# A GRU of 200 steps on eight cores: the step's elementwise chain in two parts of 32 sequences

## The chip, the cores and the metric

The kernel runs on the 8 cores of one Trainium2 chip, one launch, the same program on each core over its own 64 of 512 sequences. The time is the device time in microseconds (us) of the slowest core. The engines are named as the profile names them: PE (TensorE, matrix products; PEld are its weight loads), ACT (ScalarE), DVE (VectorE), POOL (GpSimd) and SP (SyncE, queue of transfers).

## What is computed

```python
x = emb[item_seq]; mask = item_seq != 0           # item_seq [512, 200], emb [12500, 128]
def step(h, inp):                                 # 200 steps, h [512, 128]
    x_t, m_t = inp
    mx = x_t @ W + b_i                            # W, U [128, 3*128]
    mh = h @ U + b_r
    z = sigmoid(mx[:, :D] + mh[:, :D])
    r = sigmoid(mx[:, D:2*D] + mh[:, D:2*D])
    hh = tanh(mx[:, 2*D:] + r * mh[:, 2*D:])
    h_new = z * h + (1.0 - z) * hh
    return where(m_t, h_new, h)
softmax(h_last @ Wout + bout)                     # [512, 100]
```

Item numbers beyond the table are clipped to its last row.

## The kernel before

Every matrix is held turned: the 128 features lie on the partitions, the 64 sequences of a core on the columns. A step is thus a chain of operations on 128x64 tiles, 200 times in a row. Everything is fp32 except masks and warm-up operands.

**Ahead of the chain.** A tile is 128 gathered rows, that is two steps of 64 sequences. POOL gathers 100 of them with indirect transfers (L227), tile q being released by the scan of step 2q - 10 (`gather_after`, L223 to L227). A group is two tiles, four steps. PE turns the tiles (`turn`, L242), ACT copies the turned group to SBUF (`copy_group`, L343), and PE adds the projections of x for reset, z and candidate (`project`, L259) into the PSUM banks of the next group, while the present one runs. The r and the candidate banks are seeded with their biases by ACT copies (L371, L373) first; the z bank is opened by a matmul that adds a huge number where an item is masked, so that z becomes 1 there (`open_banks`, L248), and z's bias is an operand of its sigmoid. One such piece follows each step in PE's queue, by the step's number modulo 4: 0 opens z, 1 to 3 project, and 2 and 3 also turn a tile each of the group after.

**The step t** (the loops at L312, L357 and L407). Three engines work by semaphores, each in its own program order.

- PE: U_r·(z·h) into the r bank (`keep_share`) when zh is there; then `new_share`: -U_r·nzc into the r bank, which completes r's sum; with the new h, U_c·h into the candidate bank (the state share), then U_z·h into the z bank. All are issued as two column halves of 64 (L263, L265).
- ACT: r = sigmoid (L360), written to the odd columns of `gated`; z = sigmoid with bias (L362); tanh (L365); then a copy for the next group.
- DVE: a scan over 128 columns (L412) which with a zero and an r in turn gives x's share + r · state share in each odd column; it waits for two increments, the r sigmoid's and the state share's; then zh = z·h (L420), nzc = (z - 1)·tanh (L423), h = zh - nzc (L428).

The scan writes to bank 6, not in place, and its semaphore `s_pre` releases the tanh and every other step a gather.

Of the kernel before, what the change touches and what calls it, by code (L numbers as in the profile page):

```python
# [25 lines left out]
P = 128  # L26
# [5 lines left out]
WARM_FIRST = 18  # L32
WARM_SECOND = 14
WARM_GAP = 3
PINNED = 1.0e30


def gru(nc: bass.Bass, items, emb, W, U, b_both, Wout, bout, out):
# [15 lines left out]
    with ExitStack() as ctx:  # L54
# [47 lines left out]
        scanned = bank[6][:, 0:2 * SEQS]  # L102
        cand = scanned[:, 1::2]
# [12 lines left out]
        def r_seed():  # L116
            return biases[:, R_BIAS:R_BIAS + 1].to_broadcast([P, COLS])

# [14 lines left out]
        def cand_h_step(t):  # L133
            return cand_step(t)[:, 0::2]

# [24 lines left out]
        s_seed_head = sem("first_groups_seeded")  # L160
        s_seed = sem("later_groups_seeded")
# [6 lines left out]
        s_r_and_share = sem("r_and_state_share_ready")  # L168
# [36 lines left out]
        def _(pool):  # L205
# [25 lines left out]
        def _(pe):  # L231
# [13 lines left out]
            def open_banks(g):  # L245

                for q in range(g * GROUP_TILES, (g + 1) * GROUP_TILES):
                    pe.matmul(group_cols(z_bank, g)[:, tile_cols(q)], masked[:, q:q + 1].to_broadcast([P, P]),  # L248
                              pins[:, :], start=q % GROUP_TILES == 0, stop=False, skip_group_check=True)

            def project(cols, g, n):

                pe.wait_ge(s_xT, g + 1)
                seeds = {1: 1, 2: 2}.get(n, 0)
                if seeds and g < 2:
                    pe.wait_ge(s_seed_head, 2 * g + seeds)
                elif seeds:
                    pe.wait_ge(s_seed, 2 * (g - 2) + seeds)
# [31 lines left out]
            write_banks(r_bank, 1)  # L290
            write_banks(c_bank, 2).then_inc(s_written, 1)
# [13 lines left out]
            for q in range(GROUP_TILES, 2 * GROUP_TILES):  # L305
                turn(q)
# [3 lines left out]
            for t in range(STEPS):  # L310
# [5 lines left out]
                if g < GROUPS:  # L316
                    if t % GROUP == 0:
                        open_banks(g)
                    else:
                        cols, n = ((group_cols(r_bank, g), 1), (group_cols(z_bank, g), 0),  # L320
                                   (cand_x_group(g), 2))[t % GROUP - 1]
                        project(cols, g, n)
                else:
                    keep_warm(WARM_GAP)
                if g + 1 < GROUPS and t % GROUP >= GROUP - GROUP_TILES:
                    turn((g + 1) * GROUP_TILES + t % GROUP - (GROUP - GROUP_TILES))
# [3 lines left out]
            pe.wait_ge(s_tanh, STEPS)  # L330
# [138 lines left out]
```

## Time and profile before

| | us |
|---|---|
| median of 3 runs (343.86 to 344.51) | 343.99 |
| the profiled execution | 342.77 |
| its span on the slowest core, core 1 | 341.0 |
| core spans, die 0 (cores 0 to 3) | 339.9 to 341.0 |
| core spans, die 1 (cores 4 to 7) | 338.4 to 339.5 |

The span of core 1 holds 301.4 us of PE, 214.3 of DVE and 201.1 of ACT, and the granted clock is between 0.996 and 1.000 on every core. The profile has one line for each kind of instruction with its count, its time and the idle time before it; the timeline has them in order. Start times are counted from the first instruction of the core. Matmuls are pipelined, so that PE's busy time is no work done at its peak, and the ends of matmuls are modelled.

### The profile page before, as it was taken

How to read it: one execution, taken by the hardware profiler on the slowest of the kernel's cores; microseconds unless marked ns; L12 is line 12 of the kernel's file. 1: busy time of each engine (PE TensorE's matmuls, PEld its weight loads, DVE VectorE, ACT ScalarE, POOL GpSimd, SP SyncE). 2: the span in 40 equal slices, each digit the busy share in tenths (PEclk: the TensorE clock that was granted, in tenths of full speed). 3: DMA queues.
4: the chain of work that ended last, by engine and by line, in shares of the span. 5: the costliest groups of instructions: out<-in, count | busy, mean ns of one | idle time of the engine just before them, and what ended most of it. 6: DMA issues, size and time to landing. Idle time of an engine off the chain costs nothing.

```text
span 341.0 us, 9885 instructions; the slowest of 8 cores (338.4 to 341.0 us)
## 1 busy us (share of the span) xinstructions
PE 301.4 (88%) x3738; PEld 206.3 (60%) x3738; DVE 214.3 (63%) x814; ACT 201.1 (59%) x755; POOL 95.8 (28%) x110
## 2 busy tenths in 40 slices
PE   8788998998998999899899899899899989989994
PEld 6556566666665666566656666566566656666652
DVE  1366666666666666666666666666666666666664
ACT  3356656656656656665665665665665666566554
POOL 5323232232332322323323223233232232332200
PEclk9999999999999999999999999999999999999999
DMA  4100000001000010000000000000000101000000
GB/s 82 30 23 19 25 17 23 26 17 27 25 17 25 17 25 24 18 25 25 18 23 17 26 26 15 25 25 18 25 16 25 26 17 25 24 19 25 17 0 6
DMA packets 4192, 7.77 MB, mean 23 GB/s; under 512 B 2288, under 2 KB 2544, under 8 KB 4144
## 3 DMA queue, kind: packets, MB, share of 16 engines
q0 software_dynamic: 3200, 6.56, 7.3%
q1 hardware_dynamic: 800, 0.57, 0.9%
q8 instruction: 30, 0.49, 0.6%
q14 instruction: 18, 0.15, 0.2%
q10 hardware_dynamic: 144, 0.00, 0.0%
HBM read 7.10 MB, written 0.03 MB: 21 GB/s over the span
## 4 chain that ended last, share of the span: by engine, by line
PE 84%; ACT 6%; issue 5%; DVE 4%; ACTq 0%
PE bank L263 48%; PE bank L259 27%; ACT z L362 5%; DVE zh L420 4%; PE bank L265 4%; PE bank L242 3%; PE bank L235 2%; PE bank L285 0%; ACT L376 0%; DVE bank L412 0%; ACTq L54 0%; DVE ones L381 0%; DVE probs L435 0%; ACT gated L360 0%; PE bank L248 0%
## 5 line engine op out<-in xcount | busy, mean ns | idle before, releaser
L227 POOL DMA_INDIRECT x<-emb,row x100 | 94.5, 945 | 223.3 <-DVE bank L412 220.1
L412 DVE TENSOR_TENSOR_SCAN bank<-gated,bank 128x128 f32<-128x128 f32 x200 | 85.7, 428 | 94.0 <-ACT gated L360 94.0
L259 PE MATMUL bank<-xT,W_sb 128*128 128x256 f32 x300 | 104.3, 430 | 0.5 <-issue 0.5
L360 ACT ACTIVATE gated<-bank 128x64 f32<-128x64 f32 x200 | 46.0, 230 | 86.4 <-PE bank L265 85.4
L263 PE MATMUL bank<-zh,U_sb 128*64 128x64 f32 x398 | 65.4, 246 | 33.7 <-DVE zh L420 23.3
L263 PEld LDWEIGHTS bank<-zh,U_sb 128*64 128x64 f32 x398 | 38.0, 134 | 93.4 <-DVE zh L420 49.2
L263 PE MATMUL bank<-h,U_sb 128*64 128x64 f32 x796 | 88.6, 234 | 0.0
L265 PE MATMUL bank<-h,U_sb 128*64 128x64 f32 x796 | 88.6, 234 | 0.0
L362 ACT ACTIVATE z<-bank,biases 128x64 f32<-128x64 f32 x200 | 62.8, 314 | 41.2 <-PE bank L265 23.9
L263 PEld LDWEIGHTS bank<-h,U_sb 128*64 128x64 f32 x796 | 61.1, 136 | 12.2
L265 PE MATMUL bank<-zh,U_sb 128*64 128x64 f32 x398 | 65.4, 246 | 0.0
L265 PE MATMUL bank<-nzc,minus_U 128*64 128x64 f32 x398 | 62.8, 240 | 0.0
L263 PE MATMUL bank<-nzc,minus_U 128*64 128x64 f32 x398 | 62.8, 240 | 0.0
L265 PEld LDWEIGHTS bank<-h,U_sb 128*64 128x64 f32 x796 | 61.1, 136 | 0.0
L420 DVE TENSOR_TENSOR zh<-z,h 128x64 f32<-128x64 f32 x200 | 45.0, 225 | 17.9 <-issue 1.4
L259 PEld LDWEIGHTS bank<-xT,W_sb 128*128 128x128 f32 x300 | 44.8, 188 | 10.7 <-issue 0.7
L428 DVE TENSOR_TENSOR h<-zh,nzc 128x64 f32<-128x64 f32 x200 | 44.9, 225 | 6.8
L423 DVE SCALAR_TENSOR_TENSOR nzc<-z,bank 128x64 f32<-128x64 f32 x200 | 44.0, 220 | 1.9
L365 ACT ACTIVATE bank<-bank 128x64 f32<-128x64 f32 x200 | 41.8, 209 | 3.6
L263 PEld LDWEIGHTS bank<-nzc,minus_U 128*64 128x64 f32 x398 | 38.0, 134 | 4.4
L265 PEld LDWEIGHTS bank<-nzc,minus_U 128*64 128x64 f32 x398 | 38.0, 134 | 0.0
L265 PEld LDWEIGHTS bank<-zh,U_sb 128*64 128x64 f32 x398 | 38.0, 134 | 0.0
(46 smaller groups left out, 152.0 us busy)
## 6 DMA issues: line engine op xcount, KB each, us to landing
x<-emb,row POOLq DMA_INDIRECT x100, 2.6
W_sb<-W SPq DMA_DIRECT2D x1, 192.0 KB
U_sb<-U SPq DMA_DIRECT2D x1, 192.0 KB
items_sb<-items SPq DMA_DIRECT2D x1, 50.0 KB, 2.3
Wout_sb<-Wout SPq DMA_DIRECT2D x1, 50.0 KB
bout_sb<-bout SPq DMA_DIRECT2D x1, 50.0 KB
probs_out<-probs SPq DMA_DIRECT2D x1, 25.0 KB, 1.8
both<-b_both ACTq DMA_DIRECT2D x1, 3.0 KB, 2.5
```

The costliest lines, as they stand in the source:

```text
L227: pool.indirect_dma_start(x[:, q, :], None, emb, bass.IndirectOffsetOnAxis(row[:, q:q + 1], 0)).then_inc(s_x[q % GATHERS], 16)
L242: pe.matmul(turned[:, tile_cols(q)], x[:, q, :], ident[:, :], start=True, stop=True, is_transpose=True, skip_group_check=True).then_inc(s_ ...
L259: return pe.matmul(cols, gate(W_sb, n), xT[g % 2][:, :], start=False, stop=False, skip_group_check=True)
L263: pe.matmul(out[0:P // 2, :], weights[:, 0:P // 2], moving, start=start, stop=stop, tile_position=(0, 0), skip_group_check=True)
L265: return pe.matmul(out[P // 2:P, :], weights[:, P // 2:P], moving, start=start, stop=stop, tile_position=(0, P // 2), skip_group_check=True)
L360: act.activation(r, step_cols(r_bank, t), ACT.Sigmoid).then_inc(s_r_and_share, 1)
L362: act.activation(z[:, :], step_cols(z_bank, t), ACT.Sigmoid, bias=biases[:, Z_BIAS:Z_BIAS + 1]).then_inc(s_z, 1)
L365: act.activation(cand, cand, ACT.Tanh).then_inc(s_tanh, 1)
L412: dve.tensor_tensor_scan(scanned, gated[:, :], cand_step(t), 0.0, ALU.mult, ALU.add).then_inc(s_pre, 1)
L420: dve.tensor_tensor(zh[:, :], z[:, :], h[:, :], ALU.mult).then_inc(s_zh, 1)
L423: dve.scalar_tensor_tensor(out=nzc[:, :], in0=z[:, :], scalar=1.0, in1=cand, op0=ALU.subtract, op1=ALU.mult).then_inc(s_nzc, 1)
L428: dve.tensor_tensor(h[:, :], zh[:, :], nzc[:, :], ALU.subtract).then_inc(s_h, 1)
```

## The change

- z's bias goes into a seed as r's does: ACT copies it to the z bank (after step 1 modulo 4), and the sigmoid has no bias operand. `open_banks` no longer starts the bank but adds to it, after the projections of step 3 modulo 4.
- Both tiles of the next group are turned after step 0 modulo 4; the candidate's seed moves to step 2 and the order of z's and the candidate's pieces follows.
- The r sigmoid, scan, tanh, nzc and h are two instructions each, for sequences 0 to 31 and 32 to 63. The first scan writes to bank 6 and the second in place. z's sigmoid and zh stay whole, and PE waits for both parts of nzc and of h.
- A gather is released by the first scan of its step.
- Two warm-up matmuls become writes to the z banks.

```diff
-        scanned = bank[6][:, 0:2 * SEQS]
-        cand = scanned[:, 1::2]
+        scanned_first = bank[6][:, 0:SEQS]
+        HALF = SEQS // HALVES
...
+        def half(tensor, i):
+
+            return tensor[:, i * HALF:(i + 1) * HALF]
+
+        def pairs(tensor, i):
+
+            return tensor[:, i * 2 * HALF:(i + 1) * 2 * HALF]
+
+        def scanned(t, i):
+
+            return scanned_first if i == 0 else pairs(cand_step(t), 1)
+
+        def cand(t, i):
+            return scanned(t, i)[:, 1::2]
...
                 if q >= AT_ONCE:
-                    pool.wait_ge(s_pre, gather_after(q) + 1)
+                    pool.wait_ge(s_pre, HALVES * gather_after(q) + 1)
...
             def open_banks(g):
 
+                pe.wait_ge(s_z_seed, g + 1)
                 for q in range(g * GROUP_TILES, (g + 1) * GROUP_TILES):
                     pe.matmul(group_cols(z_bank, g)[:, tile_cols(q)], masked[:, q:q + 1].to_broadcast([P, P]),
-                              pins[:, :], start=q % GROUP_TILES == 0, stop=False, skip_group_check=True)
+                              pins[:, :], start=False, stop=False, skip_group_check=True)
...
-                pe.wait_ge(s_nzc, t)
+                pe.wait_ge(s_nzc, HALVES * t)
                 by_columns(step_cols(r_bank, t), minus_U[:, :], nzc[:, :], False, True).then_inc(s_reset, 1)
-                pe.wait_ge(s_h, t)
+                pe.wait_ge(s_h, HALVES * t)
...
             project(group_cols(z_bank, 0), 0, 0).then_inc(s_update, 1)
-            for q in range(GROUP_TILES, 2 * GROUP_TILES):
-                turn(q)
...
                     if t % GROUP == 0:
+                        for q in range(g * GROUP_TILES, (g + 1) * GROUP_TILES):
+                            turn(q)
+                    elif t % GROUP == 1:
+                        project(group_cols(r_bank, g), g, 1)
+                    elif t % GROUP == 2:
+                        project(group_cols(z_bank, g), g, 0)
+                    else:
+                        project(cand_x_group(g), g, 2)
                         open_banks(g)
...
-                act.activation(r, step_cols(r_bank, t), ACT.Sigmoid).then_inc(s_r_and_share, 1)
+                act.activation(half(r, 0), half(step_cols(r_bank, t), 0), ACT.Sigmoid).then_inc(s_r_and_share, 1)
+                act.activation(half(r, 1), half(step_cols(r_bank, t), 1), ACT.Sigmoid).then_inc(s_r_second, 1)
                 act.wait_ge(s_update, t + 1)
-                act.activation(z[:, :], step_cols(z_bank, t), ACT.Sigmoid,
-                               bias=biases[:, Z_BIAS:Z_BIAS + 1]).then_inc(s_z, 1)
-                act.wait_ge(s_pre, t + 1)
-                act.activation(cand, cand, ACT.Tanh).then_inc(s_tanh, 1)
+                act.activation(z[:, :], step_cols(z_bank, t), ACT.Sigmoid).then_inc(s_z, 1)
+                for i in range(HALVES):
+                    act.wait_ge(s_pre, HALVES * t + i + 1)
+                    act.activation(cand(t, i), cand(t, i), ACT.Tanh).then_inc(s_tanh, 1)
...
                 elif t % GROUP == 1 and 2 <= g < GROUPS:
-                    act.copy(cand_pairs(g), cand_seed()).then_inc(s_seed, 1)
+                    act.copy(group_cols(z_bank, g), z_seed()).then_inc(s_z_seed, 1)
+                elif t % GROUP == 2 and 2 <= g < GROUPS:
+                    act.copy(cand_pairs(g), cand_seed()).then_inc(s_cand_seed, 1)
...
                 dve.wait_ge(s_r_and_share, 2 * (t + 1))
-                dve.tensor_tensor_scan(scanned, gated[:, :], cand_step(t), 0.0, ALU.mult, ALU.add
-                                       ).then_inc(s_pre, 1)
+                dve.tensor_tensor_scan(scanned(t, 0), pairs(gated, 0), pairs(cand_step(t), 0), 0.0,
+                                       ALU.mult, ALU.add).then_inc(s_pre, 1)
+                dve.wait_ge(s_r_second, t + 1)
+                dve.tensor_tensor_scan(scanned(t, 1), pairs(gated, 1), pairs(cand_step(t), 1), 0.0,
+                                       ALU.mult, ALU.add).then_inc(s_pre, 1)
...
-                dve.wait_ge(s_tanh, t + 1)
-                dve.scalar_tensor_tensor(out=nzc[:, :], in0=z[:, :], scalar=1.0, in1=cand,
-                                         op0=ALU.subtract, op1=ALU.mult).then_inc(s_nzc, 1)
-
-                dve.wait_ge(s_nzc, t + 1)
+                for i in range(HALVES):
+                    dve.wait_ge(s_tanh, HALVES * t + i + 1)
+                    dve.scalar_tensor_tensor(out=half(nzc, i), in0=half(z, i), scalar=1.0, in1=cand(t, i),
+                                             op0=ALU.subtract, op1=ALU.mult).then_inc(s_nzc, 1)
+
                 dve.wait_ge(s_zh, t + 1)
-                dve.tensor_tensor(h[:, :], zh[:, :], nzc[:, :], ALU.subtract).then_inc(s_h, 1)
+                for i in range(HALVES):
+                    dve.wait_ge(s_nzc, HALVES * t + i + 1)
+                    dve.tensor_tensor(half(h, i), half(zh, i), half(nzc, i), ALU.subtract).then_inc(s_h, 1)
```

## Rows read from the trace of the kernel before

**Rows 1.** The page: busy us (share of the span) and instructions of each engine.
```profile
PE 301.4 (88%) x3738; PEld 206.3 (60%) x3738; DVE 214.3 (63%) x814; ACT 201.1 (59%) x755; POOL 95.8 (28%) x110
```

**Rows 2.** The page: the chain that ended last, by engine.
```profile
PE 84%; ACT 6%; issue 5%; DVE 4%; ACTq 0%
```

**Rows 3.** Instructions by line and shape: busy us, mean ns | idle before, releasers.
```profile
L412 DVE TENSOR_TENSOR_SCAN bank<-gated,bank 128x128 f32<-128x128 f32 x200 | 85.7, 428 | 94.0 <-ACT gated L360 94.0
...
L362 ACT ACTIVATE z<-bank,biases 128x64 f32<-128x64 f32 x200 | 62.8, 314 | 41.2 <-PE bank L265 23.9 <-PE bank L259 2.0
...
L360 ACT ACTIVATE gated<-bank 128x64 f32<-128x64 f32 x200 | 46.0, 230 | 86.4 <-PE bank L265 85.4 <-PE bank L259 1.0
L420 DVE TENSOR_TENSOR zh<-z,h 128x64 f32<-128x64 f32 x200 | 45.0, 225 | 17.9 <-issue 1.4 <-ACT z L362 0.8
L428 DVE TENSOR_TENSOR h<-zh,nzc 128x64 f32<-128x64 f32 x200 | 44.9, 225 | 6.8
...
L423 DVE SCALAR_TENSOR_TENSOR nzc<-z,bank 128x64 f32<-128x64 f32 x200 | 44.0, 220 | 1.9
L365 ACT ACTIVATE bank<-bank 128x64 f32<-128x64 f32 x200 | 41.8, 209 | 3.6
...
L371 ACT COPY bank<-biases 128x512 f32<-128x512 f32 x48 | 28.0, 584 | 0.0
```

**Rows 4.** Timeline of core 1, two steps at mid-run: start us, us, engine line.
```profile
162.06 0.43 DVE L412 TENSOR_TENSOR_SCAN bank<-gated,bank 128x128 f32<-128x128 f32 x1 [0.44 <-ACT gated L360]
162.17 0.31 ACT L362 ACTIVATE z<-bank,biases 128x64 f32<-128x64 f32 x1
...
162.52 0.23 DVE L420 TENSOR_TENSOR zh<-z,h 128x64 f32<-128x64 f32 x1
...
163.03 0.27 PE L263 MATMUL bank<-nzc,minus_U 128*64 128x64 f32 x1
...
163.25 0.94 POOL L227 DMA_INDIRECT x<-emb,row  x1 [2.30 <-DVE bank L412]
...
163.40 0.22 PE L263 MATMUL bank<-h,U_sb 128*64 128x64 f32 x1
...
163.42 0.23 ACT L360 ACTIVATE gated<-bank 128x64 f32<-128x64 f32 x1 [0.40 <-PE bank L265]
...
163.68 0.43 DVE L412 TENSOR_TENSOR_SCAN bank<-gated,bank 128x128 f32<-128x128 f32 x1 [0.44 <-ACT gated L360]
163.90 0.31 ACT L362 ACTIVATE z<-bank,biases 128x64 f32<-128x64 f32 x1 [0.25 <-PE bank L265]
164.14 0.21 ACT L365 ACTIVATE bank<-bank 128x64 f32<-128x64 f32 x1
164.25 0.23 DVE L420 TENSOR_TENSOR zh<-z,h 128x64 f32<-128x64 f32 x1
...
164.39 0.22 DVE L423 SCALAR_TENSOR_TENSOR nzc<-z,bank 128x64 f32<-128x64 f32 x1
```

**Rows 5.** Timeline of core 1, DVE ahead of the loop.
```profile
3.94 0.15 DVE L399 TENSOR_TENSOR biases<-both 128x2 f32<-128x2 f32 x1
4.01 0.15 DVE L400 COPY biases<-both 128x1 f32<-128x1 f32 x1
```

**Rows 6.** Waits of core 1: engine line <- releaser: us, times, longest.
```profile
ACT z L362 <- PE bank L265: 23.9, 94, 0.5
```

**Rows 7.** Waits of core 4, on the other die.
```profile
ACT z L362 <- PE bank L265: 0.6, 4, 0.2
```

**Rows 8.** Timeline of core 1, the step after the seventh gather's release.
```profile
16.09 0.94 POOL L227 DMA_INDIRECT x<-emb,row  x1 [4.69 <-DVE bank L412]
...
17.50 0.31 ACT L362 ACTIVATE z<-bank,biases 128x64 f32<-128x64 f32 x1 [0.52 <-PE bank L265]
```

**Rows 9.** Spans and clocks of the two dies.
```profile
die 0 (median of its cores): 340.4 us, clock 0.998
die 1 (median of its cores): 338.9 us, clock 0.998
```

More of the change, by code:

```diff
@@ L31 @@
 AT_ONCE = 6
-WARM_FIRST = 18
+WARM_FIRST = 16
 WARM_SECOND = 14
@@ L35 @@
 PINNED = 1.0e30
+HALVES = 2
 def gru(nc: bass.Bass, items, emb, W, U, b_both, Wout, bout, out):
@@ L100, in gru @@
         r_bank, z_bank, c_bank = bank[0:2], bank[2:4], bank[4:6]
-        scanned = bank[6][:, 0:2 * SEQS]
-        cand = scanned[:, 1::2]
+        scanned_first = bank[6][:, 0:SEQS]
+        HALF = SEQS // HALVES
+        assert SEQS == HALVES * HALF and HALVES == 2
         warm = bank[7][:, COLS:2 * COLS]
@@ L117, in r_seed, with z_seed @@
             return biases[:, R_BIAS:R_BIAS + 1].to_broadcast([P, COLS])
+        def z_seed():
+            return biases[:, Z_BIAS:Z_BIAS + 1].to_broadcast([P, COLS])
         def cand_seed():
@@ L159, in gru @@
         s_written = sem("gate_banks_written")
-        s_seed_head = sem("first_groups_seeded")
-        s_seed = sem("later_groups_seeded")
+        s_r_seed = sem("r_seeded")
+        s_cand_seed = sem("cand_seeded")
+        s_z_seed = sem("z_seeded")
         s_ones = sem("ones_ready")
@@ L167, in gru @@
         s_reset = sem("reset_summed")
-        s_r_and_share = sem("r_and_state_share_ready")
+        s_r_and_share = sem("first_half_r_and_state_share_ready")
+        s_r_second = sem("second_half_r_ready")
         s_update = sem("update_summed")
@@ L245, in open_banks @@
             def open_banks(g):
+                pe.wait_ge(s_z_seed, g + 1)
                 for q in range(g * GROUP_TILES, (g + 1) * GROUP_TILES):
                     pe.matmul(group_cols(z_bank, g)[:, tile_cols(q)], masked[:, q:q + 1].to_broadcast([P, P]),
-                              pins[:, :], start=q % GROUP_TILES == 0, stop=False, skip_group_check=True)
+                              pins[:, :], start=False, stop=False, skip_group_check=True)
             def project(cols, g, n):
                 pe.wait_ge(s_xT, g + 1)
[L254 to L258, printed above, removed]
+                pe.wait_ge((s_z_seed, s_r_seed, s_cand_seed)[n], g + 1)
                 return pe.matmul(cols, gate(W_sb, n), xT[g % 2][:, :], start=False, stop=False, skip_group_check=True)
@@ L290, in _ @@
             write_banks(r_bank, 1)
+            write_banks(z_bank, 1)
             write_banks(c_bank, 2).then_inc(s_written, 1)
@@ L317, in _ @@
                     if t % GROUP == 0:
+                        for q in range(g * GROUP_TILES, (g + 1) * GROUP_TILES):
[6 more added lines that the diff above has]
+                        project(cand_x_group(g), g, 2)
                         open_banks(g)
[L319 to L322, printed above, removed]
                 else:
                     keep_warm(WARM_GAP)
-                if g + 1 < GROUPS and t % GROUP >= GROUP - GROUP_TILES:
-                    turn((g + 1) * GROUP_TILES + t % GROUP - (GROUP - GROUP_TILES))
             pe.wait_ge(s_out_params, 32)
-            pe.wait_ge(s_tanh, STEPS)
-            pe.wait_ge(s_nzc, STEPS)
+            pe.wait_ge(s_tanh, HALVES * STEPS)
+            pe.wait_ge(s_nzc, HALVES * STEPS)
             pe.matmul(logits, ident[:, 0:SEQS], bout_sb[:, :], start=True, stop=False, skip_group_check=True)
-            pe.wait_ge(s_h, STEPS)
+            pe.wait_ge(s_h, HALVES * STEPS)
             pe.matmul(logits, h[:, :], Wout_sb[:, :], start=False, stop=True,
@@ L349, in _ @@
             for g in range(2):
[L350 to L351 removed]
+                act.copy(group_cols(r_bank, g), r_seed()).then_inc(s_r_seed, 1)
+                act.copy(cand_pairs(g), cand_seed()).then_inc(s_cand_seed, 1)
+                act.copy(group_cols(z_bank, g), z_seed()).then_inc(s_z_seed, 1)
             act.wait_ge(s_U, 16)
@@ L370, in _ @@
                 elif t % GROUP == 1 and 2 <= g < GROUPS:
-                    act.copy(cand_pairs(g), cand_seed()).then_inc(s_seed, 1)
+                    act.copy(group_cols(z_bank, g), z_seed()).then_inc(s_z_seed, 1)
+                elif t % GROUP == 2 and 2 <= g < GROUPS:
+                    act.copy(cand_pairs(g), cand_seed()).then_inc(s_cand_seed, 1)
                 elif t % GROUP == GROUP - 1 and g + 1 < GROUPS:
-                    act.copy(group_cols(r_bank, g + 1), r_seed()).then_inc(s_seed, 1)
+                    act.copy(group_cols(r_bank, g + 1), r_seed()).then_inc(s_r_seed, 1)
             act.wait_ge(s_top, 1)
```

4 lines of the change are left out of this document (1 added, 3 removed).

## Prediction, made before the changed kernel was run

> **What bounds the kernel now.** I read the busy shares first, then the chain, then the groups with their idle time, and at last the timeline of two steps. PE is busy for 88% of the span [rows 1] and holds 84% of the chain [rows 2], and yet it isn't the bound: a pipelined matmul counts as busy while it drains, and the gaps between PE's pieces are filled with work for the next group. The groups show it the other way round: DVE's scan sits idle for 94.0 us until r is there, and r's sigmoid for 85.4 us until PE's sum is there [rows 3]. Each waits for the one before. It is a ring of latencies, and the timeline gives its length: scan at 162.06 and at 163.68 [rows 4], 1.62 us a step, and 200 x 1.62 = 325 us of the 341. The reader should follow it from 163.03: first nzc matmul; r at 163.42; scan 163.68; tanh 164.14; nzc 164.39; and the next step's first nzc matmul 1.62 after the last, at 164.65 [rows 4]. Between the end of one and the start of the next lie 0.03 to 0.05 us. What isn't on this ring costs nothing: z's sigmoid, zh, h, ACT's copies and all of PE's filling.
>
> Two neighbours lie very near to it. The scan waits for the state share too: its last matmul begins at 163.40 and lasts 0.22, so to 163.62, and r ends at 163.65 [rows 4]; it has some 0.02 us to spare. And the z sum: z starts 0.11 after the scan's start at 162.17, but 0.22 after it at 163.90 [rows 4]. The later one is the step in which a gather runs on POOL (163.25, for 0.94). On core 1 ACT waited 94 times for z's sum, 23.9 us in all [rows 6]; on core 4 of the other die only 4 times [rows 7]. There are 94 gathers after the first six. So a gather makes the end of PE's z sum show 0.10 us late on die 0 and not on die 1. Before the change that hides: tanh and nzc come later still.
>
> **The change, on the ring.** Where two parts run, the path goes through the second, except for r, where it goes through the first.
> - r: 32 columns fewer. ACT's slope is (584 - 209)/(512 - 64) = 0.84 ns a column [rows 3], so -0.027 us. The second r starts about 0.11 later, ends at 0.32 and is wanted only by the second scan at 0.45 (times from r's start): hidden by 0.1.
> - Scans: a DVE instruction of two columns takes 0.15 [rows 5], the scan of 128 takes 0.428 [rows 3], so 2.15 ns a column, and a half scan takes 0.15 + 0.14 = 0.29. The next instruction can start ahead of the end: 4.01 follows 3.94 though that one lasts 0.15 [rows 5], an overlap of 0.08. So the second half scan ends 0.21 + 0.29 = 0.50 after the first's start: +0.07. No row shows two scans behind one another. The bounds are full overlap by that row, +0.07, and none, +0.15 with nothing saved; I take the first since the rows nearest to it are of the same engine.
> - tanh -0.027 by the same slope. nzc: (225 - 150)/62 = 1.2 ns a column at most [rows 3, 5], so -0.035.
> - Sum: -0.027 + 0.07 - 0.027 - 0.035 = -0.02, and with 0.005 for rounding of each kind, between -0.01 and -0.02. I take -0.015, times 200 = **-3.0 us**.
>
> **The change, beside the ring.** z without its bias is 0.314 - 0.230 = 0.08 shorter [rows 3], at no gain, as z isn't late. zh now waits for the second scan's issue: at 0.45 + 0.21 = 0.66 from r's start, where it was 0.72 (162.52 against the scan's 162.06, itself 0.26 behind r) [rows 4]. First nzc at 0.66 + 0.15 = 0.81, second at 0.98 when its tanh is done: DVE's queue has 0.06 to spare. h's parts follow; the first can't go before the second nzc is issued, and the second h is bound by the second nzc, so the state share comes 0.035 earlier against nzc's matmul, about as r does. The cover of both is thin: if a half instruction held DVE for 0.03 more, h and the share would set the scan's start, +0.02 a step, +4 us.
>
> ACT gets one more seed per group, 256 columns, 0.37 by slope; it stands behind the second tanh, where 0.58 for 512 columns fits already [rows 3] before the next r. PE loses a turn from steps 2 and 3 and gets the z opening in step 3; nothing waits there but zh's matmuls, due later than the filling's end. The seeds' semaphores that PE now waits for are set a step earlier at least, behind the same tanh; queued behind that wait is only the next step. Ahead of the loop two more seeds fall into ACT's wait for the first turned tiles. All nothing, each at most 0.1 us a group (5 us) if its cover were gone.
>
> **The gathers** are the term that decides. POOL starts 0.76 after the scan that released it (162.49 to 163.25), which is 0.17 ahead of the next r at 163.42 [rows 4]. After the change the first scan ends at 0.26 - 0.027 + 0.29 = 0.52 from r's start, where the whole one ended at 0.69. POOL is then at 0.52 + 0.76 = 1.28, with the next r at 1.61: 0.33 ahead of it. So everything PE does comes 0.16 later as the gather sees it. Counted from the gather's start, the z sum was due for ACT at +0.54 (0.37 behind r, as at 162.17) and came at +0.65 (163.90). The state share was due at +0.43 (163.68) and was punctual. In the changed kernel it is the **state share** that is due at 0.33 + 0.21 = +0.54, in the very place where z's sum was held until +0.65. z, now due at +0.67, gets out behind it. Was the delay z's own? The step of [rows 8] speaks for the place and not for z: there z waited 0.52, so r had ended at 16.98 and begun at 16.75, and z was due 0.37 behind that, at 17.12. The gather had started at 16.09: z was due at +1.03 and held until +1.41, another delay at another distance. If the delay goes by place, the first scan starts at +0.65 instead of +0.56: 0.085 a gather with the 0.02 to spare taken off. 92 gathers x 0.085 = +7.8 us. Two gathers of the start are of the kind of [rows 8]. There nzc came at 17.50 + 0.31 + 0.03 + 0.14 = 17.98 where 16.75 + 0.97 = 17.72 was due; held state shares would cost the whole delay, about 0.37 in place of 0.26 each: +0.2 us. This holds on die 0, which has the slowest cores [rows 9].
>
> The Trainium skill speaks against this term ("SBUF — State Buffer", section "Who interferes with whom": among the engines only the port pair of VectorE and GpSimd is contended, and TensorE and ScalarE never wait on anyone). By that rule a gather wouldn't touch PE's sums, and the rival below would hold. The 94 waits against 4 [rows 6, 7] don't agree with it as far as PE's completion is concerned.
>
> **Sum.** 342.77 - 3.0 + 7.8 + 0.2 = 347.8 for the profiled execution; the median of the runs is 1.2 above that execution, so 343.99 + 5.0 = **349.0**. Its own range is 346.5 (a delay shorter by 0.03) to 352 (DVE's queue adding to it).
>
> **Rivals.**
> - *The plain gain.* The delay is z's own, or falls beside the state share. For: in both places seen it was z's sum that was late, and the sums beside it were on time; both explanations give the same rows. Then 343.99 - 3.0 = **341.0**, 339.5 to 342.5. It decides against my forecast if the share is less than 0.02 late.
> - *Part of it:* the share is held for 0.03 to 0.04 only, since the first scan ends sooner or later than I have it by 0.04. 92 x 0.035 = 3.2, so **344**.
> - *No overlap of the scans.* The second scan starts when the first has ended: +0.08 a step, +16 us, and POOL then comes at 0.40 ahead of r, where the share just escapes. 343.99 - 3.0 + 16 = 357, and up to 360 with the 0.03 of a semaphore. Against: the overlap in [rows 5]. The Trainium skill has this as its rule ("VectorE: DVE Perf Modes", section "The DRAIN you can't avoid": a next operation doesn't start until the pipe is empty). The trace has two starts 0.07 apart with a duration of 0.15, so it doesn't hold here for small copies; whether it does for scans no row tells.
>
> **Chances.** 0.52 for 349.0; 0.28 for 341.0; 0.12 for 357 to 360; 0.08 for 344. A difference of 0.2% (0.7 us) is about what a measurement of this kernel can tell from none. Faster 0.28 + 0.03; same 0.05; slower 0.52 + 0.12 = 0.64. Range 340.0 to 352.0: it leaves out the third rival and the edge of the first. As cases of both signs hold most of the chance: the likeliest one's own range is 346.5 to 352.
>
> **What would show it.** The two dies part: die 0 near 346 us, die 1 near 336, which has the 3 us and none of the delay. In a step with a gather on core 1 the first scan starts 0.3 after the first r, with the state share as its releaser; in the others 0.23. Half scans of 0.29 with starts 0.21 apart, tanh halves 0.18, nzc halves 0.19; step 1.61 without a gather and 1.69 with one. If both dies gain alike, the delay was z's own. If the second scan starts behind the first's end, it is the third rival. I would be wrong altogether if the half instructions kept the whole ones' durations (then +0.09 a step, 18 us).

## The result, and the profile after

The changed kernel takes 368.25 us (median of 4 runs, 367.74 to 382.54) against 344.25 before; the ratio is 1.069 with a 95% interval of 1.067 to 1.071. I had forecast 349.0 with a range of 340 to 352. The direction came out as forecast, but by another sum than the one that I had named, and the time lies far outside the range. (The run of 382.54 us had a granted clock of 0.964 to 0.981 on die 1 and is left out of the ratio.)

The spans of the cores, of the profiled execution (367.74 us), show that two different things happened:

```profile
core 0: 330.3 us, clock 0.998
core 1: 331.6 us, clock 0.998
...
core 4: 333.8 us, clock 1.000
core 5: 365.9 us, clock 0.998
core 6: 331.8 us, clock 0.996
core 7: 354.0 us, clock 0.990
```

Six of eight cores gained 5 to 10 us on their 338 to 341 us of before. Two lost, and the slowest core is the time. TensorE's granted clock is 0.990 to 1.000, before it was 0.996 to 1.000, so it isn't that.

**What was gained.** A step with a gather on core 1 (start us, us, engine line; beside [rows 4], from 163.25 on):

```profile
173.34 0.94 POOL L249 DMA_INDIRECT x<-emb,row  x1 [2.22 <-DVE bank L439]
...
173.62 0.20 ACT L381 ACTIVATE gated<-bank 128x32 f32<-128x32 f32 x1 [0.16 <-PE bank L284]
...
173.69 0.22 PE L284 MATMUL bank<-h,U_sb 128*64 128x64 f32 x1
173.71 0.20 ACT L382 ACTIVATE gated<-bank 128x32 f32<-128x32 f32 x1
...
173.85 0.30 DVE L436 TENSOR_TENSOR_SCAN bank<-gated,bank 128x64 f32<-128x64 f32 x1 [0.44 <-ACT gated L381]
...
173.96 0.23 ACT L384 ACTIVATE z<-bank 128x64 f32<-128x64 f32 x1
174.05 0.27 DVE L439 TENSOR_TENSOR_SCAN bank<-gated,bank 128x64 f32<-128x64 f32 x1
174.18 0.36 ACT L387 ACTIVATE bank<-bank 128x32 f32<-128x32 f32 x2
174.23 0.21 DVE L447 TENSOR_TENSOR zh<-z,h 128x64 f32<-128x64 f32 x1
...
175.20 0.20 ACT L381 ACTIVATE gated<-bank 128x32 f32<-128x32 f32 x1 [0.38 <-PE bank L284]
```

From r to r it is 175.20 - 173.62 = 1.58 us, where it was 1.62. The state share isn't late: the first scan begins 0.23 behind r and has r as its releaser, though a gather runs. The durations of the halves (groups of the slowest core; beside [rows 3]):

```profile
L451 DVE SCALAR_TENSOR_TENSOR nzc<-z,bank 128x32 f32<-128x32 f32 x400 | 68.6, 185 | 0.0
L387 ACT ACTIVATE bank<-bank 128x32 f32<-128x32 f32 x400 | 67.6, 184 | 0.1
...
L436 DVE TENSOR_TENSOR_SCAN bank<-gated,bank 128x64 f32<-128x64 f32 x200 | 59.1, 296 | 96.5 <-ACT gated L381 73.3 <-PE bank L284 23.2
L439 DVE TENSOR_TENSOR_SCAN bank<-gated,bank 128x64 f32<-128x64 f32 x200 | 53.9, 270 | 0.0
L384 ACT ACTIVATE z<-bank 128x64 f32<-128x64 f32 x200 | 44.8, 224 | 53.5 <-PE bank L284 39.3 <-PE bank L278 1.2
```

The second scan starts 0.20 behind the first and lasts 0.270: 0.47 for the two, +0.04 against the whole one's 0.428, where I had +0.07.

**What was lost.** The last of these rows shows it on core 5: ACT waited 39.3 us for z's sum. The waits of core 1 have for the same pair:

```profile
ACT z L384 <- PE bank L284: 1.2, 3, 0.4
```

and those of core 5 (beside [rows 6] and [rows 7]):

```profile
ACT z L384 <- PE bank L284: 39.3, 51, 0.8
```

39.3 - 1.2 = 38 us is the size of the difference of the two spans (34 us). One of these waits in the timeline of core 5:

```profile
188.68 0.94 POOL L249 DMA_INDIRECT x<-emb,row  x1 [2.21 <-DVE bank L439]
...
188.95 0.20 ACT L381 ACTIVATE gated<-bank 128x32 f32<-128x32 f32 x1 [0.36 <-PE bank L284]
...
189.03 0.22 PE L284 MATMUL bank<-h,U_sb 128*64 128x64 f32 x1
...
189.18 0.70 PE L278 MATMUL bank<-xT,W_sb 128*128 128x256 f32 x2
...
189.39 0.27 DVE L439 TENSOR_TENSOR_SCAN bank<-gated,bank 128x64 f32<-128x64 f32 x1
...
190.04 0.22 ACT L384 ACTIVATE z<-bank 128x64 f32<-128x64 f32 x1 [0.80 <-PE bank L284]
...
190.30 0.23 DVE L447 TENSOR_TENSOR zh<-z,h 128x64 f32<-128x64 f32 x1 [0.64 <-ACT z L384]
```

Both r halves and both scans are on time. z, due 0.34 behind r at 189.29, starts at 190.04, and zh, nzc, h and the next step follow it. PE itself was not late: the last matmul of z's sum began at 189.03 and the projection queued behind it at 189.18. On core 1 z's sigmoid starts 0.27 behind the start of that last matmul (173.69, 173.96), here 1.01 behind it. What comes late is the news of the finished sum (its signal), not the sum. Counted from the gather's start, z was due at +0.61 and came at +1.36. On core 1 it is due and comes at +0.62 (173.34, 173.96). On core 5 the held step is always the one behind PE's two turns, a step in four; in the other steps of the loop with a gather z comes at +0.63 to +0.66. On core 7, 28 of the 47 steps behind the two turns are held, on cores 4 and 6 hardly one (z comes there at +0.62). In the steps without a gather, and in the last ten, nothing is held.

So my mechanism was there, a gather holding back the signal of a PE sum on one die, but it took the z sum and not the state share, and for 0.75 us, not for 0.1.

### The profile page after: what moved, and what is told of

The parts are those of the page before. It is cut to its first block, busy times and chain, and to the rows that moved or that the text cites. A ratio compares the mean times of both kernels' runs of the same rounds, so it can differ in the third digit from the quotient of the medians.

```text
span 365.9 us, 10985 instructions; the slowest of 8 cores (330.3 to 365.9 us)
## 1 busy us (share of the span) xinstructions
PE 312.9 (86%) x3738; PEld 211.8 (58%) x3738; DVE 232.1 (63%) x1414; ACT 233.7 (64%) x1205; POOL 95.8 (26%) x110
## 4 chain that ended last, share of the span: by engine, by line
PE 76%; DVE 11%; ACT 7%; issue 5%; ACTq 0%
PE bank L282 43%; PE bank L278 17%; PE bank L284 13%; DVE zh L447 5%; DVE bank L439 4%; ACT z L384 3%; ACT gated L381 3%; DVE bank L436 2%; PE bank L271 1%; PE bank L257 1%; PE bank L304 1%; ACT L400 0%; DVE h L457 0%; DVE nzc L451 0%; PE bank L264 0%
## 5 line engine op out<-in xcount | busy, mean ns | idle before, releaser
L436 DVE TENSOR_TENSOR_SCAN bank<-gated,bank 128x64 f32<-128x64 f32 x200 | 59.1, 296 | 96.5 <-ACT gated L381 73.3
L282 PEld LDWEIGHTS bank<-zh,U_sb 128*64 128x64 f32 x398 | 38.0, 134 | 100.1 <-DVE zh L447 94.9
L381 ACT ACTIVATE gated<-bank 128x32 f32<-128x32 f32 x200 | 40.1, 201 | 70.0 <-PE bank L284 68.9
L384 ACT ACTIVATE z<-bank 128x64 f32<-128x64 f32 x200 | 44.8, 224 | 53.5 <-PE bank L284 39.3
L451 DVE SCALAR_TENSOR_TENSOR nzc<-z,bank 128x32 f32<-128x32 f32 x400 | 68.6, 185 | 0.0
L387 ACT ACTIVATE bank<-bank 128x32 f32<-128x32 f32 x400 | 67.6, 184 | 0.1
L282 PE MATMUL bank<-nzc,minus_U 128*64 128x64 f32 x398 | 65.4, 246 | 0.0
L284 PE MATMUL bank<-nzc,minus_U 128*64 128x64 f32 x398 | 65.4, 246 | 0.0
L447 DVE TENSOR_TENSOR zh<-z,h 128x64 f32<-128x64 f32 x200 | 43.7, 218 | 30.5 <-ACT z L384 30.4
L457 DVE TENSOR_TENSOR h<-zh,nzc 128x32 f32<-128x32 f32 x400 | 59.6, 191 | 1.1 <-DVE nzc L451 0.6
L439 DVE TENSOR_TENSOR_SCAN bank<-gated,bank 128x64 f32<-128x64 f32 x200 | 53.9, 270 | 0.0
L282 PEld LDWEIGHTS bank<-nzc,minus_U 128*64 128x64 f32 x398 | 38.0, 134 | 13.5
L382 ACT ACTIVATE gated<-bank 128x32 f32<-128x32 f32 x200 | 38.7, 193 | 0.0
```

The costliest lines, as they stand in the source:

```text
L282: pe.matmul(out[0:P // 2, :], weights[:, 0:P // 2], moving, start=start, stop=stop, tile_position=(0, 0), skip_group_check=True)
L284: return pe.matmul(out[P // 2:P, :], weights[:, P // 2:P], moving, start=start, stop=stop, tile_position=(0, P // 2), skip_group_check=True)
L381: act.activation(half(r, 0), half(step_cols(r_bank, t), 0), ACT.Sigmoid).then_inc(s_r_and_share, 1)
L384: act.activation(z[:, :], step_cols(z_bank, t), ACT.Sigmoid).then_inc(s_z, 1)
L387: act.activation(cand(t, i), cand(t, i), ACT.Tanh).then_inc(s_tanh, 1)
L436: dve.tensor_tensor_scan(scanned(t, 0), pairs(gated, 0), pairs(cand_step(t), 0), 0.0, ALU.mult, ALU.add).then_inc(s_pre, 1)
```

## Experiments

Two theories were set against each other. **The place:** a PE sum that is due in a certain stretch after a gather's start is held to the end of this stretch, whatever kernel it is in. **The pieces:** the new order of the work (two turns, the copy, then z's sum in front of a projection) or the halves make the steps long, with a gather just being there.

Each place below is the start of z's sigmoid less the start of the step's gather. "The die concerned" is the one on which sums are held. Which of the two it is was not always the same. The experiments ran on three chips, and there it goes with the chip and not with the kernel: die 1 for every kernel on the first two, die 0 for every kernel on the third (the changed kernel again, the two waits moved, the early release with moved waits, everything together). In each case the kernel before, run beside them, had its longer spans on the same die (about 340 to 342 us against 338 to 339). The two profiles of before and after the change, with die 0 and die 1, do not say on which chip they were taken.

### The changed kernel again, with a later release, and with gathers far ahead

The unchanged text of the changed kernel served as reference.

> The changed kernel again, as reference on this chip. In its first profile six cores had 330 to 334 us and cores 5 and 7 had 366 and 354, because in one step of four (that behind the two turns) z's sum reached ACT 0.74 us late: 1.34 us after the start of the gather of that step in place of 0.60. Expected: about 368 us, the long steps on cores of die 1 again. If it is a property of the chip and not of the program, other cores or none are slow here.

367.2 us; core 7 had 367.0 and core 5 351.5, the others 330 to 332. Then the release alone was moved:

```diff
-                    pool.wait_ge(s_pre, HALVES * gather_after(q) + 1)
+                    pool.wait_ge(s_pre, HALVES * gather_after(q) + 2)
```

> Gathers are released by the second scan of the step in place of the first, 0.18 us later; nothing else differs. Theory of the place: z's sum then falls 0.42 us after the gather's start and no longer at 0.60, and the state share at 0.31; no step is held, all cores have 330 to 334 us, time about 333. Theory that the step itself is slow (two turns, copy, then z's sum in front of a projection, with a gather anywhere in it): 7.0 us a group on core 5 as before, 366 to 368 us.

**336.43 us; the ratio to the kernel before is 0.979 (0.974 to 0.984).** The timeline of core 5, of the die concerned:

```profile
162.91 0.94 POOL L249 DMA_INDIRECT x<-emb,row  x1 [2.22 <-DVE bank L439]
...
163.02 0.20 ACT L381 ACTIVATE gated<-bank 128x32 f32<-128x32 f32 x1 [0.16 <-PE bank L284]
...
163.36 0.23 ACT L384 ACTIVATE z<-bank 128x64 f32<-128x64 f32 x1
```

z is due at +0.45 and comes at +0.45; the slowest core has 334.0 us. One number in one wait is worth 31 us: the halves as such make the kernel faster, and the release by the first scan made it slower. The theory of the pieces falls as the whole explanation, since they are all in this kernel. The time is 3 us above the 333 expected.

```diff
-AT_ONCE = 6
+AT_ONCE = 100
```

> All gathers are issued one behind the other from the start, none is released by a scan; POOL is done after some 100 x 1.2 = 120 us. If gathers cause the long steps, no step behind 125 us is longer than 1.60 us on any core, and the whole is near 331 to 340 us, by how often a sum happens to be held in the first 120 us. If the long steps have nothing to do with gathers, they go on to the end on core 5: 366 us.

Here I was wrong by more than 100 us: 468.19 us, and again only on one die (330.4 to 331.5 us on the other). Slices of the slowest core's page, 11.6 us each:

```profile
PE   7100200002001999999999999999999999999996
...
POOL 6777777777500000000000000000000000000000
PEclk9655555555555899999999999999999999999999
```

While gathers follow one another without a gap, PE does almost nothing. Its granted clock falls to 0.5, the lower level, as PE goes idle, but three steps of that stretch take 34 to 52 us each from z to z on core 5, which no clock explains. The first four steps there take until 150 us, though the last gather starts at 124; afterwards each takes 1.58 as everywhere. This is the hold of PE's signals in its pure form, and here it takes all three sums. In the timeline of core 5, the last matmul of the step begins at 16.78; r's sigmoid starts at 39.54, the scan, with the state share, at 51.19, and z's sigmoid at 62.78:

```profile
16.78 0.22 PE L284 MATMUL bank<-h,U_sb 128*64 128x64 f32 x1
...
39.54 0.20 ACT L381 ACTIVATE gated<-bank 128x32 f32<-128x32 f32 x1 [20.72 <-remote]
...
51.19 0.29 DVE L436 TENSOR_TENSOR_SCAN bank<-gated,bank 128x64 f32<-128x64 f32 x1 [34.69 <-issue]
...
62.78 0.23 ACT L384 ACTIVATE z<-bank 128x64 f32<-128x64 f32 x1 [22.95 <-remote]
```

The releaser is given as another core only because the profile finds none near; by program it is PE's sum. PE's matmuls of all three sums were done by 17.0, and the signals then came 11.6 us apart.

```diff
-                    pool.wait_ge(s_pre, HALVES * gather_after(q) + 1)
+                    pool.wait_ge(s_pre, HALVES * (gather_after(q) + 1) + 1)
```

> Gathers are released one step later (by the first scan of odd steps): the place within the step is the same, z's sum due 0.60 us after the gather's start, but it is now the steps 0 and 2 modulo 4 that have a gather, in which PE goes on with two turns and with z's projection. Place alone: long steps as before, 360 us and more. Place together with what surrounds it (ACT's copy of the turned group in the step before): other count of long steps, perhaps none, 331 to 334 us.

398.15 us, cores 5 and 7 at 392.9 and 396.3. The gather steps are now 0 and 2 modulo 4, z is due at +0.62 as before, and on core 5 practically every gather step is held until +1.36 (ACT waits 70.1 us for z's sum, 92 times). So at this place z's sum is held with two turns behind it, with z's projection behind it, and in the changed kernel with r's projection behind it (steps 1 modulo 4), but not with the candidate's projection (steps 3 modulo 4). The place alone does not decide here.

### Other places, and something else behind z's sum

One warm-up matmul between z's sum and the projection in the steps that were held:

```diff
                     elif t % GROUP == 1:
+                        pe.wait_ge(s_xT, g + 1)
+                        keep_warm(1)
                         project(group_cols(r_bank, g), g, 1)
```

> The changed kernel with one warm-up matmul more (0.1 us of PE) between z's sum and the projection, in the steps 1 modulo 4 only, which are the long ones. Theory of what follows: z's sum is held because a projection is queued right behind it; with the filler between, the steps 1 modulo 4 are no longer held, time near 334. Theory of the place: the sum still falls 0.60 us after the gather's start, cores of one die have 350 to 368 us as before.

368.32 us; 50 waits of ACT for z's sum on core 5 (38.9 us), as in the changed kernel. The projection's matmuls right behind the sum aren't the cause. PE's wait for xT still stands right behind the sum in this run. Then two more releases:

```diff
-                    pool.wait_ge(s_pre, HALVES * gather_after(q) + 1)
+                    pool.wait_ge(s_r_second, gather_after(q) + 1)
```

> The changed kernel with gathers released by the second half of the r sigmoid, 0.24 us before the first scan's end: the gather starts earlier, so that its next step has PE's reset sum due at 0.50, the state share at 0.72 and z's sum at 0.84 us after the gather's start. If PE's signals are held anywhere from about 0.5 to 1.34 us after the start on the cores concerned, each gather step there is longer by 0.5 to 0.9 us: 94 x 0.5 to 0.9 = 380 to 415 us. If only the place 0.60 is bad: near 334.

375.33 us, below the 380 to 415 of one theory and far from the 334 of the other. z is due at +0.88 on core 1; on core 5, where the step of the gather begins 0.07 later, it is due at +0.93 to +0.95 and comes at +1.36 to +1.46, every time:

```profile
ACT z L384 <- PE bank L284: 48.6, 94, 0.6
```

All four cores of the die are concerned (363.7 to 373.5 us). Reset sum and state share were punctual all the same, against my expectation that anything from 0.5 on is held: on core 5 r starts at +0.59 and the first scan at +0.82, both 0.27 to 0.28 behind the start of their last matmul, as in steps without a gather.

```diff
-                    pool.wait_ge(s_pre, HALVES * gather_after(q) + 1)
+                    pool.wait_ge(s_nzc, HALVES * gather_after(q) + 1)
```

> The changed kernel with gathers released by the first half of nzc, 0.43 us behind the first scan's end: z's sum is due 0.17 us after the gather's start, but the reset sum of the step behind falls at 1.40, the sum of the zh and nzc products in between. If a held signal is one that falls between 0.5 and 1.34 us after the start, nothing of PE's is due there: 331 to 334 us on all cores, the best place. If a gather costs wherever it lies, 340 and more.

337.42 us, where 331 to 334 was expected. z is due at +0.18 and never held in the loop; what is left are steps of 1.62 to 1.63 us on core 7, where the reset sum of the next step is due at +1.42 and comes up to 0.06 late. The slowest core has 335.6.

### One part alone: z seeded and the pieces moved, whole operations

```diff
-HALVES = 2
+HALVES = 1
...
-                act.activation(half(r, 1), half(step_cols(r_bank, t), 1), ACT.Sigmoid).then_inc(s_r_second, 1)
...
-                dve.wait_ge(s_r_second, t + 1)
-                dve.tensor_tensor_scan(scanned(t, 1), pairs(gated, 1), pairs(cand_step(t), 1), 0.0,
-                                       ALU.mult, ALU.add).then_inc(s_pre, 1)
```

> Only one part of the change: z seeded, its bias operand gone, the turns and seeds moved; r, scan, tanh, nzc and h are whole operations as before. The ring is unchanged, so 1.62 us a step by both theories. z's sum falls about 0.51 us after the gather's start as in the kernel before, the state share at 0.40. Expected 343 to 345 us, no difference; if the moved pieces (two turns in front of a gather step) bring the long steps, 360 and more.

357.64 us (ratio 1.039, 1.033 to 1.045), and this on all cores alike: 351.9 to 355.2. Each step has 1.69 us. DVE's timeline on core 1 shows the cause: h starts 0.10 behind nzc's end, where it was 0.04 in the kernel before (nzc, then h, then the scan, now with PE's state share as its releaser):

```profile
161.83 0.22 DVE L447 SCALAR_TENSOR_TENSOR nzc<-z,bank 128x64 f32<-128x64 f32 x1
162.15 0.23 DVE L453 TENSOR_TENSOR h<-zh,nzc 128x64 f32<-128x64 f32 x1
162.81 0.43 DVE L435 TENSOR_TENSOR_SCAN bank<-gated,bank 128x128 f32<-128x128 f32 x1 [0.44 <-PE bank L284]
```

The diff had turned the order of two waits: for zh and then for nzc, in place of nzc and then zh. Turned back:

```diff
-                dve.wait_ge(s_zh, t + 1)
                 for i in range(HALVES):
                     dve.wait_ge(s_nzc, HALVES * t + i + 1)
+                    dve.wait_ge(s_zh, t + 1)
```

> z seeded and the pieces moved, whole operations, as in the run before with this, but with the kernel before's order of DVE's two waits in front of h (for nzc, then for zh). There h started 0.10 us behind nzc's end with the order turned, 0.04 with this one. Theory that the order alone made each step 0.07 us longer: 1.62 us a step and 343 to 344 us. If the moved pieces did it: 357 us again.

343.01 us, as the kernel before. Core 1:

```profile
161.84 0.22 DVE L447 SCALAR_TENSOR_TENSOR nzc<-z,bank 128x64 f32<-128x64 f32 x1
162.10 0.22 DVE L453 TENSOR_TENSOR h<-zh,nzc 128x64 f32<-128x64 f32 x1
162.76 0.43 DVE L435 TENSOR_TENSOR_SCAN bank<-gated,bank 128x128 f32<-128x128 f32 x1 [0.44 <-ACT gated L381]
```

So the seed and the moved pieces are worth nothing by themselves, as forecast, and with whole operations the turned waits cost 14 us. That they cost nothing with halves is argued and not run: in the changed kernel's trace the first h starts at 174.69, before the second nzc has ended (174.39 and 0.37).

The run of 357.64 us holds something else that bears on the theory of the place. With h later in the step, z's sum is due at +0.61, 0.01 before the place where it was held in the changed kernel on the same chip, with the same pieces and the same waits of PE behind it. On the four cores of the die concerned it is on time in every gather step of the loop. Core 7:

```profile
166.86 0.94 POOL L249 DMA_INDIRECT x<-emb,row  x1 [2.44 <-DVE bank L435]
...
167.46 0.22 ACT L383 ACTIVATE z<-bank 128x64 f32<-128x64 f32 x1 [0.21 <-PE bank L284]
```

In the run of 343.01 us, too, z's sum is due at +0.54 and nearly always comes at +0.54 on that die, where the kernel before, with its other order of pieces, had it at +0.60 to +0.65 (in a profile that was not taken beside this run). What makes the difference these runs don't show.

### Does the place hurt the kernel before too?

```diff
-                    pool.wait_ge(s_pre, gather_after(q) + 1)
+                    pool.wait_ge(s_r_and_share, 2 * (gather_after(q) + 1))
```

> The kernel before the change, whole operations, with gathers released by r (the scan's own releaser) in place of the scan, 0.46 us earlier. z's sum of the next step is then due 0.98 us after the gather's start instead of 0.51. Theory of the place: on one die it is held until 1.38, 0.3 us later than tanh and nzc bear, and 94 steps of 200 are longer by about 0.26 us: 368 us, with 1.62 us a step on the other die. Theory that the halves bring the long steps: 343 to 344 us, as before.

369.9 us, on the kernel before with one wait changed: it holds no halves, no moved piece. Die 1 has a median of 364.2 us, die 0 of 338.5. On core 5, a gather had started at 160.98, z was due 0.38 behind r at 161.98 (+1.00) and came at +1.39:

```profile
160.98 0.94 POOL L227 DMA_INDIRECT x<-emb,row  x1 [2.60 <-ACT gated L360]
...
161.60 0.23 ACT L360 ACTIVATE gated<-bank 128x64 f32<-128x64 f32 x1 [0.40 <-PE bank L265]
...
161.87 0.43 DVE L412 TENSOR_TENSOR_SCAN bank<-gated,bank 128x128 f32<-128x128 f32 x1 [0.44 <-ACT gated L360]
...
162.37 0.31 ACT L362 ACTIVATE z<-bank,biases 128x64 f32<-128x64 f32 x1 [0.54 <-PE bank L265]
```

The forecast was 368 us by the theory of the place and 344 by its rival. So a gather that starts earlier is enough to lose the time; neither halves nor moved pieces are needed for it. That any sum due in the stretch is held is not shown, and this run speaks against it: r, due at +0.62, and the scan with the state share, at +0.89, start as on core 1 of the other die, and only z's sum is held.

### Six semaphores for gathers

```diff
-GATHERS = 8
+GATHERS = 6
```

on top of the release by the second scan.

> The changed kernel released by the second scan, and with 6 semaphores for gathers in place of 8. With 8, gathers 6 and 7 have one wait and start 0.27 us behind their release, all others have two and start 0.76 behind; with 6 all that are released in the loop have two. Theory of the place: gathers 6 and 7 then no longer hold z's sum in steps 3 and 5 (1.99 and 2.03 us each on the cores concerned, against 1.58), the slowest core loses some 0.9 us: about 335.5, and these steps are 1.6 us. If the start does not depend on the number of waits: 336.4 as with 8.

336.0 us, ratio 0.976 (0.971 to 0.981). Steps 3 and 5 on cores 5 to 7, 1.8 to 2.0 us long with 8 semaphores, now have the common length (core 4 still has a long step 3), and the slowest core has 333.4 in place of 334.0, on another chip. The later start of gathers 6 and 7 is in the trace; the gain in time is smaller than the intervals.

### PE's waits behind z's sum

In the changed kernel PE has two waits, long fulfilled, between z's sum and each projection. They were moved ahead of the state share, first for all three projections of a group (and taken out of `project`, which the cut leaves out):

```diff
                 pe.wait_ge(s_h, HALVES * t)
+                g = t // GROUP + 1
+                if g < GROUPS and t % GROUP > 0:
+                    pe.wait_ge(s_xT, g + 1)
+                    pe.wait_ge((s_r_seed, s_z_seed, s_cand_seed)[t % GROUP - 1], g + 1)
                 by_columns(cand_h_step(t), gate(U_sb, 2), h[:, :], False, True).then_inc(s_r_and_share, 1)
```

> The changed kernel, with PE's two waits of a projection (long fulfilled) moved from between z's sum and the projection to a place ahead of the state share. The order of the matmuls is the same. Theory of the place: z's sum is due 0.60 us after the gather's start and is held as before, 350 to 368 us. Theory that PE's own waits behind z's sum are what is held up while a gather runs: the long steps are gone or wander to another sum, and z's sum is on time.

342.22 us. The long steps are gone but for one or two, while every fourth step is 0.12 us longer on all cores (336.6 us and more): there the candidate's seed isn't ready yet when PE asks for it ahead of the share. In these steps z's sum is due at +0.75, and on cores 5 and 7 of the die concerned it is on time in all but two. Core 7:

```profile
165.50 0.94 POOL L249 DMA_INDIRECT x<-emb,row  x1 [2.22 <-DVE bank L444]
...
166.25 0.22 ACT L389 ACTIVATE z<-bank 128x64 f32<-128x64 f32 x1 [0.18 <-PE bank L285]
```

To part the two, only steps 1 and 2 modulo 4, beside the changed kernel on the same chip:

```diff
-                if g < GROUPS and t % GROUP > 0:
+                if g < GROUPS and t % GROUP in (1, 2):
```

> The changed kernel as it is, as the reference of this call. Both theories: 360 to 370 us, long steps of 2.3 us on two cores of one die.

> The changed kernel with PE's waits of the projections of steps 1 and 2 modulo 4 moved ahead of the state share; those of step 3, where the candidate's seed is late, stay. Theory that PE's waits behind z's sum are part of it: no long steps, z's sum (due 0.60 us after the gather's start) comes at 0.60 to 0.64, slowest core 331 to 334, time 334 to 336. Theory of the place alone: 360 to 370 us as the changed kernel.

366.75 us for the changed kernel, 336.98 with the two waits moved. The place, +0.62, is kept on the cores not concerned, and on core 1 of the die concerned z now comes at +0.63 to +0.67 in every step of the loop but one. The waits of that core, first of the changed kernel:

```profile
ACT z L384 <- PE bank L284: 37.5, 49, 0.8
```

and with the waits moved:

```profile
ACT z L389 <- PE bank L285: 2.7, 6, 0.8
```

The same on the kernel before with early release, where z is due at +1.00:

> The kernel before with early release (369.9 us; z's sum due 0.98 us after the gather's start and held until 1.38 on one die), with PE's waits of all projections moved ahead of the state share, where they are long fulfilled. Theory of the waits: z's sum is on time, 343 to 344 us. Theory of the place alone: 365 to 370 us.

369.23 us, no difference; on core 1:

```profile
ACT z L369 <- PE bank L264: 50.2, 92, 0.6
```

So neither theory had it whole. At the place +0.62 the waits decide whether z gets out at +0.65 or is held until +1.36, and with them moved +0.75 is free too. From about +0.9 on z is held with them and without them. Why a wait that is long fulfilled matters, and why whole operations were free at +0.61 with the waits in place, is open. At last everything together:

> Halves, release by the second scan, 6 semaphores for gathers, and the waits of steps 1 and 2 modulo 4 moved. If moved waits help at the place 0.42 too, where nothing was held in the loop, the only gain left is at the start: 335 to 336 us, as with the waits in place (336.0).

336.67 us (ratio 0.978, 0.973 to 0.984): at +0.45 there is nothing left for the waits to save.

The places in one table, on the most delayed cores of the die concerned:

| kernel | z due | z came | time, us |
|---|---|---|---|
| release by the first nzc | +0.18 | +0.19 | 337.4 |
| release by the second scan | +0.45 | +0.45 | 336.4 |
| whole operations, pieces moved | +0.54 | +0.54 | 343.0 |
| before | +0.54 | +0.64 | 344.3 |
| whole operations, waits for h turned | +0.61 | +0.61 | 357.6 |
| changed | +0.62 | +0.65 or +1.36 | 368.3 |
| changed, waits moved | +0.62 | +0.65 | 337.0 |
| changed, all waits moved, every fourth step | +0.75 | +0.75 | 342.2 |
| release by r's second half | +0.93 | +1.40 | 375.3 |
| before, release by r | +1.00 | +1.40 | 369.9 |

## Why the prediction missed

- **Which view bounds the kernel:** right. The ring of latencies is the bound: 0.04 to 0.05 us less on it gave 9 us on the cores of the die on which nothing was held.
- **The ring's sum, -3.0 us:** right in sign, too small by a factor near 3. The step went from 1.62 to 1.58. Of the terms, r (-0.029), tanh (-0.025) and nzc (-0.035) came as worked out; the mis-sized one is the pair of scans, +0.04 and not +0.07, as the second is shorter than the first (0.270 against 0.296) and starts 0.09 ahead of its end. With the rounding that I took to the cautious side, -0.019 to -0.015, this makes up the difference.
- **The overlap of scans:** right to take it. The second scan started at 174.05, before the first had ended at 174.15. The sentence that I cited from the Trainium skill ("VectorE: DVE Perf Modes", "The DRAIN you can't avoid") would have had it at 174.15 or later. The same section says that a next operation that isn't held starts earlier, and the trace agrees with that.
- **The hidden parts:** right for the seed and the moved pieces (343.01 us with these alone), but for the order of two waits in front of h, which the diff shows and I passed over. It costs 14 us where h is whole.
- **The gathers, +7.8 us: the step that failed.** "In the changed kernel it is the **state share** that is due at 0.33 + 0.21 = +0.54, in the very place where z's sum was held until +0.65. z, now due at +0.67, gets out behind it." I let the delay go by the place, whatever sum is due there. The runs show that in the loop it falls on z's sum: the share was on time at +0.51 in the changed kernel, at +0.82 with the release by r's second half and at +0.89 in the kernel before with early release, while z's sum, due at +0.62, was held until +1.36. A held step is 2.20 to 2.23 us long, where I had 1.69 for a step with a gather, and the waits for z's sum come to 39.3 us on core 5 in place of the +7.8. Share and z also come 0.03 and 0.05 sooner than I had them, as the shorter ring (1.58, not 1.61) brings the next step nearer to the gather that was released in the last; whether the share would have been held at +0.54 no run shows. That the time went up as forecast is luck: another sum did it, on two cores of eight, where I had all of one die.
- **And the size:** I took the delay from the one row that stood nearest, 0.10. [rows 8] had the other one, until +1.41, and I used it only to argue that the place matters, for two gathers. The rows told of two ways out, at +0.65 and at about +1.4, and the sum allowed for one. A sum due between them cost 0.38 there; the same bound with z due at +0.67 would have given, as an estimate, 94 x 0.7 = 66 us as the upper end. The range left that end out without a reason.
- **The Trainium skill's rule on ports** ("SBUF — State Buffer", "Who interferes with whom": TensorE never waits on anyone): the traces agree with it as far as PE's own work goes, since its matmuls ran on time in the held step (189.03, 189.18). What came late is the signal, and with it ACT's start, 468 us with gathers back to back on one die against 331 on the other. That a rule on ports would settle this too was my inference, and it failed.
- **The rival of the plain gain** was right that the delay is z's and not the share's, and wrong that z's delay stays hidden. It is what the kernel gives with the other release: 336.4 us, even better than its 341.0.

## What to carry to other kernels

A change that makes a chain shorter also moves every independent thing that is released from the chain; write down for each its place relative to the engines it can disturb, and treat two different delays in the trace as two bounds, not as one and an exception. When a kernel loses on some cores and gains on the others, move the release alone before giving up the change: here one wait turned +7% into -2%. In front of an operation on the chain, the order of two waits is worth a look: the kernel before, without the 0.06 us of loss, has the one that is fulfilled last first.

## What the runs showed that I had not expected

- A gather by POOL can keep the signal of a finished PE sum back until 1.30 to 1.46 us after the gather's start, which is 0.4 to 0.5 past the end of its 0.94 us on POOL, and on one die only. With gathers back to back four steps took until 150 us there, while the other die did them in some 7 us and had 331 us in all. What in the chip does this the runs don't show. That it is one die, for all kernels the same one on a chip, stays unexplained; so does why, between +0.6 and +1.0 in the loop, z's sum is held and r's and the share's are not, and why on the die concerned cores 5 and 7 were held in up to one step of four and cores 4 and 6 almost never at +0.62, while with the release by r's second half all four were.
- A gather starts 0.27 us behind its release with one wait in front of it and 0.76 behind with two; with 6 semaphores in place of 8, all of those in the loop had two.
- The changed kernel and its variants have five steps that are 0.11 to 0.36 us longer from scan to scan, the same ones on all cores (in one of them, on core 0, DVE's first h starts 0.30 us behind nzc with nothing to wait for). They cost about 1.2 us. Their cause is open.
- nzc, then h: 0.10 us between them with the wait for zh first and the wait for nzc second, 0.04 the other way round.
